# Second attention of a two-layer model: half rotation by row-swapping transfers, output halves moved to the next turn's first steps, second row of maxima turned amid the value projection

**Profile.** How to read it: one execution, slowest core, us unless ns; L and a number is a source line. 1 busy time by engine, 2 the same in 40 slices (tenths; PEclk the granted TensorE clock), 3 DMA queues, 4 the chain that set the end, 5 groups by cost and what they waited for, 6 DMA issues and landing times. The chain is left out here.

```text
span 2896.1 us, 46482 instructions
## 1 busy us (share of the span) xinstructions
PE 2567.1 (89%) x14656; PEld 1450.6 (50%) x14656; DVE 2144.4 (74%) x3564; ACT 1620.6 (56%) x2716; POOL 411.9 (14%) x544
## 2 busy tenths in 40 slices
PE   4788888888587489999999999999999969999998
PEld 2111111111554255555555555555555548888888
DVE  5999999998675689888988898888988732232232
ACT  2899999999232145555455545555555434445343
POOL 0000000000332222221122112221222000000000
PEclk7899999999898789999999999999999979999999
DMA  5411111100000100000000000000000010000000
GB/s 157 93 34 34 27 22 33 33 16 1 8 1 9 43 21 21 10 20 20 20 10 20 20 20 10 20 20 20 14 16 20 1 66 5 5 5 5 5 5 8
DMA packets 37991, 66.48 MB, mean 23 GB/s; under 512 B 4957, under 2 KB 22502, under 8 KB 37386
## 3 DMA queue, kind: packets, MB, share of 16 engines
q1 hardware_dynamic: 37898, 65.24, 8.0%
HBM read 37.70 MB, written 10.49 MB: 17 GB/s over the span
## 5 line engine op out<-in xcount | busy, mean ns | idle before, releaser
L357 DVE TENSOR_REDUCE s_neg_max<-s_scores 128x1 f32<-128x1024 f32 x512 | 597.6, 1214 | 35.5 <-PE s_scores L298 28.6
L382 ACT ACTIVATE s_exps<-s_scores,s_neg_max 128x1024 f32<-128x1024 f32 x512 | 568.4, 1112 | 58.7 <-DVE s_neg_max L357 54.7
L1199 ACT ACTIVATE s_exps<-s_scoresT 128x512 f32<-128x512 f32 (+3 forms) x640 | 279.2, 466 | 264.5 <-PE s_scoresT L1081 132.9
L1287 DVE TENSOR_REDUCE s_max<-s_scores 128x1 f32<-128x132 f32 (+7 forms) x512 | 369.6, 751 | 43.9 <-PE s_scores L1051 39.5
L298 PE MATMUL s_scores<-s_q_stack,s_k_stack 96*128 96x512 bf16 x1024 | 314.0, 393 | 86.2 <-ACT s_exps L382 49.6
L1327 DVE TENSOR_TENSOR s_exp_sum<-s_exp_sum,s_exps 128x1024 f32<-128x1024 f32 (+4 forms) x384 | 343.4, 894 | 14.8 <-PE s_outT L1103 7.7
L1077 PE MATMUL s_scoresT<-s_q,s_kHH 128*128 128x512 f32 (+3 forms) x768 | 330.3, 430 | 2.3 <-ACT s_exps L1199 1.3
L1580 ACT ACTIVATE s_hT<-s_ps_h,s_b 128x512 f32<-128x512 f32 x288 | 192.9, 688 | 230.3 <-PE s_ps_h L1513 229.6
L1667 DVE SCALAR_TENSOR_TENSOR s_acc<-s_ps_o,s_gates,s_acc 128x128 f32<-128x128 f32 x256 | 72.1, 344 | 305.9 <-PE s_ps_o L1526 305.9
L312 PE MATMUL s_post_acc<-s_exps,s_v_scaled 128*32 128x512 f32 x2048 | 276.0, 612 | 22.5 <-ACT post L372 21.8
L298 PEld LDWEIGHTS s_scores<-s_q_stack,s_k_stack 96*128 96x128 bf16 x1024 | 60.7, 98 | 428.0 <-ACT s_exps L382 378.2
(11 more groups left out here) (196 smaller groups left out, 3836.4 us busy)
## 6 DMA issues: line engine op xcount, KB each, us to landing
s_h_batch<-hT SPq DMA_DIRECT2D x32, 512.0 KB, 3.3
s_q_stack<-q_parts SPq DMA_DIRECT2D x48, 192.0 KB
s_k_stack<-k_parts SPq DMA_DIRECT2D x48, 192.0 KB
s_w<-qkv_wT SPq DMA_DIRECT2D x32, 192.0 KB, 2.4
k_parts<-s_qk_parts SPq DMA_DIRECT2D x40, 128.0 KB, 2.4
q_parts<-s_qk_parts SPq DMA_DIRECT2D x24, 128.0 KB, 2.4
s_w<-w1T SPq DMA_DIRECT2D x1, 2304.0 KB, 9.0
s_w<-w2T SPq DMA_DIRECT2D x1, 2304.0 KB
```

The costliest lines, as they stand in the source:

```text
L357: nc.vector.tensor_reduce(nm[:, u % RING, h:h + 1], ps[n % RING][:], AX, ALU.max, negate=True).then_inc(max_ready, 1)
L382: nc.scalar.activation(e[:, u % RING, h, :], ps[n % RING][:], ACT.Exp, bias=nm[:, u % RING, h:h + 1], accum_out=den[:, u % RING, h:h + 1]) ...
L1199: nc.scalar.activation(out[:, 0:n_q], stp[r][:, 0:n_q], ACT.Exp, scale=SCALE).then_inc(st_free, 1)
L1287: last = nc.vector.tensor_reduce(dst, src, AX, ALU.max)
```

**Old kernel.**

| what | value |
|---|---|
| time, median of 3 (range) | 2903.02 us (2899.24 to 2903.97) |
| profiled execution: its own time, its span | 2898.47 us, 2896.1 us |
| PE / DVE / ACT / POOL busy in the span | 89% / 74% / 56% / 14% |
| one turn, stretch 1900.00 to 1941.00 (41.00 us): PE, DVE, ACT, POOL busy | 39.78, 36.16, 21.80, 8.55 us |
| granted TensorE clock in that stretch | 1.00 |
| sums at the end of a turn to the next turn's first transposed scores | 1940.83 to 1941.84 us |
| 128x1024 shuffle on DVE / sine multiply on POOL, mean | 1313 / 2911 ns |
| 64x1024 copy on ACT, mean | 1053 ns |
| output projection of one half on PE (8 matmuls) | 1.11 us |
| PE in 1902 to 2262 us: waits for the last maxima before the turn of the row | 5.8 us, 8 times |

**Task.**

```python
def rotate_half(x):
    x1 = x[..., ::2]
    x2 = x[..., 1::2]
    return jnp.stack((-x2, x1), axis=-1).reshape(x.shape)
def apply_rope(t):
    ...
    return t * cos + rotate_half(t) * sin
h = rms_norm(x, norm_weight)
q, k, v = jnp.split(h @ w_qkv.T, 3, axis=-1)          # then split into heads
q = apply_rope(q)
k = apply_rope(k)
k = jnp.concatenate([pm, k], axis=2)
v = jnp.concatenate([pm, v], axis=2)
scores = jnp.einsum('bhid,bhjd->bhij', q, k) * scale   # masked causally
attn = jax.nn.softmax(scores, axis=-1)
out = jnp.einsum('bhij,bhjd->bhid', attn, v)
...
return out @ w_out.T
```

**Change tried.**

- Copy and transfers: ScalarE copies each projected q and k tile from PSUM to SBUF (`raw`), which releases the PSUM tile. Two transfers for each tile then write its rows with neighbours exchanged into the sine operand (`swapped`). VectorE's cosine product out of PSUM and its shuffle are gone, and so is GpSimd's sine product.
- Products: VectorE makes both, in place in SBUF: q's cosine at step 5, k's sine at 10, k's cosine at 11, q's sine at 12. Both sums of the rotation come at step 13, where q's was at 7.
- Output: both halves of a pair are normalised and projected two turns behind, at steps 0 and 2 and at steps 1 and 4. Before, the first half was done one turn behind, at steps 9 and 11, and the second at steps 1 and 3.
- Row: the second row of maxima is turned between the fourth and the fifth tile of the value projection, where it was turned ahead of it.
- Since q and k tiles are released by ScalarE's copy, their uses are no longer counted in `sa_free`; a second ring (`sav`) counts the rest.

```diff
-    SUMS_AT, NORM_AT, OUT_AT = 7, (9, 1), (11, 3)
-    STACKS_AT = {0: [(0, 0)], 1: [(0, 1)], 2: [(1, 1), (0, 2)], 3: [(1, 0)], 4: [(1, 2)], 5: [(0, 3)], 6: [(1, 3)]}
+    SUMS_AT, NORM_AT, OUT_AT = 7, (0, 2), (1, 4)
+    STACKS_AT = {0: [(0, 0)], 1: [(0, 1)], 2: [(0, 2), (1, 1)], 3: [(1, 0)], 4: [(1, 2)], 5: [(0, 3)], 6: [(1, 3)]}
...
-    SIN_AT, ROPE_AT = 6, (7, 13)
+    RAW_AT = {1: 0, 3: 1}
+    COS_AT, SIN_AT, ROPE_AT = {5: 0, 11: 1}, {12: 0, 10: 1}, 13
+    RECIP_AT = 0
...
+            def swapped(n, t):
+
+                sp.wait_ge(raw_done, n * 2 + t + 1)
+                for a in range(2):
+                    sp.dma_start(sh[t][a::2, :], t1[t][1 - a::2, :]).then_inc(swap_done[t], 16)
+
             def body(n, p, before, ahead):
                 if n is None:
                     return
+                if ahead is not None:
+                    for t in range(2):
+                        swapped(ahead, t)
...
-            def proj_v(n, p):
+            def proj_v(n, p, between):
                 s = sa_use()
                 for t in range(NI):
+                    if t == TC:
+                        between()
...
-                    if past is not None and m == OUT_AT[1]:
-                        proj_out(past, 1)
+                    if past is not None and m in OUT_AT:
+                        proj_out(past, OUT_AT.index(m))
                     if before is not None and m == SUMS_AT:
                         sums(before, 0)
-                    if before is not None and m == OUT_AT[0]:
-                        proj_out(before, 0)
                     if n is not None and m == TURN_AT[0]:
                         max_turn(n, 0)
                     if before is not None and m >= 2:
                         pv(before, 1 - p, m - 2, uses)
-                    if n is not None and m == TURN_AT[1]:
-                        max_turn(n, 1)
+
                 if ahead is not None:
-                    proj_v(ahead, 1 - p)
+                    proj_v(ahead, 1 - p, lambda: max_turn(n, 1))
...
+            def raw(n, t, use, r):
+                act.wait_ge(sa_full, use + 1)
+                wait_if(act, rope_done, (n - 1) * 2 + t + 1)
+                nc.scalar.activation(t1[t][:], sa[r][:], ACT.Copy).then_inc(raw_done, 1)
...
-            def rotate(n, t):
-                s, use = full()
-                nc.vector.tensor_tensor(t1[t][:], s[:], rope[:, 0, :], ALU.mult)
-                nc.vector.stream_shuffle(sh[t][:], s[:], swap).then_inc(sa_free, 1)
-                return use
-
-            def sine_k(n, use):
-                dve.wait_ge(sa_free, use + 1)
-                nc.vector.tensor_tensor(sh[1][:], sh[1][:], rope[:, 1, :], ALU.mult).then_inc(sin_k_done, 1)
+            def cosine(n, t):
+
+                dve.wait_ge(swap_done[t], n * 32 + 32)
+                nc.vector.tensor_tensor(t1[t][:], t1[t][:], rope[:, 0, :], ALU.mult).then_inc(cos_done, 1)
+
+            def sine(n, t):
+                dve.wait_ge(swap_done[t], n * 32 + 32)
+                nc.vector.tensor_tensor(sh[t][:], sh[t][:], rope[:, 1, :], ALU.mult).then_inc(sin_done[t], 1)
...
-                    if ahead is not None and m in ROPE_AT:
-                        roped(ahead, ROPE_AT.index(m))
...
+                    if ahead is not None and m in SIN_AT:
+                        sine(ahead, SIN_AT[m])
+                    if ahead is not None and m in COS_AT:
+                        cosine(ahead, COS_AT[m])
+                    if ahead is not None and m == ROPE_AT:
+                        for t in range(2):
+                            roped(ahead, t)
...
-            def sine_q(n):
-
-                use, _ = sar.next()
-                wait_if(pool, kl_done, n * 2)
-                pool.wait_ge(sa_free, use + 1)
-                nc.gpsimd.tensor_tensor(sh[0][:], sh[0][:], rope[:, 1, :], ALU.mult).then_inc(sin_done, 1)
```

More of the change, by code:

```diff
@@ L836, in attention1 @@
     TURN_AT, LAST_MAX_AT = (10, 13), 12
-    SUMS_AT, NORM_AT, OUT_AT = 7, (9, 1), (11, 3)
-    STACKS_AT = {0: [(0, 0)], 1: [(0, 1)], 2: [(1, 1), (0, 2)], 3: [(1, 0)], 4: [(1, 2)], 5: [(0, 3)], 6: [(1, 3)]}
+    SUMS_AT, NORM_AT, OUT_AT = 7, (0, 2), (1, 4)
+    STACKS_AT = {0: [(0, 0)], 1: [(0, 1)], 2: [(0, 2), (1, 1)], 3: [(1, 0)], 4: [(1, 2)], 5: [(0, 3)], 6: [(1, 3)]}
     STACK_NO = {piece: k + 1 for k, piece in enumerate(x for m in sorted(STACKS_AT) for x in STACKS_AT[m])}
-    SIN_AT, ROPE_AT = 6, (7, 13)
+    RAW_AT = {1: 0, 3: 1}
+    COS_AT, SIN_AT, ROPE_AT = {5: 0, 11: 1}, {12: 0, 10: 1}, 13
+    RECIP_AT = 0
     SA_USES = 2 * (1 + 2 + 2 * len(USES) + 2)
+    SAV_USES = SA_USES - 4
     ST_USES = 2 * (2 * NB + 2 + 2)
@@ L880, in attention1 @@
         sa_full, sa_free, st_full, st_free = sem("sa_full"), sem("sa_free"), sem("st_full"), sem("st_free")
-        sin_done, rope_done, stack_done, ql_done, kl_done = sem("sin_done"), sem("rope_done"), sem("stack_done"), sem("ql_done"), sem("kl_done")
+        rope_done, stack_done, ql_done, kl_done = sem("rope_done"), sem("stack_done"), sem("ql_done"), sem("kl_done")
         m_done, pv_done, add_done = sem("m_done"), sem("pv_done"), sem("add_done")
@@ L884, in attention1 @@
         vpm_done = sem("vpm_done")
-        sin_k_done = sem("sin_k_done")
+        raw_done, cos_done, sin_done = sem("raw_done"), sem("cos_done"), [sem("sin_done0"), sem("sin_done1")]
+        swap_done = [sem("swap_done0"), sem("swap_done1")]
         with nc.Block() as prep:
@@ L1005, in _ @@
                 load_w(p, p)
+            for t in range(2):
+                swapped(0, t)
             pairs(sp, body, (st,))
@@ L1009, in _, with sa_use @@
         def _(pe):
[L1010 to L1014, removed]
+            sar, sav, str_ = Ring(TURNS - 1, SA_USES), Ring(TURNS - 1, SAV_USES), Ring(TURNS - 1, ST_USES)
+            freed = [(sa_free, 0), (sa_free, 0)]
+            def sa_use(raw=None):
+                _, r = sar.next()
+                wait_if(pe, *freed[-2])
+                freed.append((sa_free, sav.next()[0] + 1) if raw is None else (raw_done, raw))
                 return sa[r]
@@ L1023, in proj_qk @@
                 pe.wait_ge(w_ready[p], n // 2 * 32 + 32)
-                s = sa_use()
+                s = sa_use(n * 2 + t + 1)
                 for c in range(2):
@@ L1129, in body @@
             def body(n, p, before, ahead):
+                if before is not None:
+                    freed[:] = [(sa_free, sav.count() - 1), (sa_free, sav.count())]
                 uses = {}
@@ L1150, in body @@
                         pv(before, 1 - p, m - 2, uses)
-                    if n is not None and m == TURN_AT[1]:
-                        max_turn(n, 1)
                 if ahead is not None:
-                    proj_v(ahead, 1 - p)
+                    proj_v(ahead, 1 - p, lambda: max_turn(n, 1))
+                elif n is not None:
+                    max_turn(n, 1)
                 if before is not None:
@@ L1157, in body @@
                 if n is None:
-                    proj_out(before, 1)
+                    for c in range(2):
+                        proj_out(before, c)
             for t in range(2):
                 proj_qk(0, 0, t)
-            proj_v(0, 0)
-            pairs(pe, body, (sar, str_))
+            proj_v(0, 0, lambda: None)
+            pairs(pe, body, (sar, sav, str_))
         @block.scalar
         def _(act):
-            st = Ring(TURNS - 1, ST_USES)
+            st, sar = Ring(TURNS - 1, ST_USES), Ring(TURNS - 1, SA_USES)
             def stacks(n, p, h, part):
@@ L1186, in exps @@
                 if j == 0:
-                    wait_if(act, oT_done, n * 2 + c - 1)
                     out = esum[c][:, h, :]
@@ L1218, in reciprocals @@
                 nc.scalar.activation(rec[c][:], rec[c][:], ACT.Exp, scale=-1.0).then_inc(rec_done, 1)
+            def raw(n, t, use, r):
+                act.wait_ge(sa_full, use + 1)
+                wait_if(act, rope_done, (n - 1) * 2 + t + 1)
+                nc.scalar.activation(t1[t][:], sa[r][:], ACT.Copy).then_inc(raw_done, 1)
             act.preload_act_table_set("natural_log_exp_and_others")
             def body(n, p, before, ahead):
+                qk_uses = []
+                if ahead is not None:
+                    qk_uses.append(sar.next())
+                if second(before) is not None:
+                    sar.next()
+                if ahead is not None:
+                    qk_uses.append(sar.next())
+                for _ in range((2 * len(USES) if n is not None else 0) + (second(before) is not None) + (ahead is not None)):
+                    sar.next()
                 for m in range(NB):
@@ L1226, in body @@
                             use = exps(before, h, m)
-                    if m == 0 and second(before) is not None:
+                    if m == RECIP_AT and second(before) is not None:
                         reciprocals(1, use)
@@ L1231, in body @@
                         reciprocals(0, logarithms(before, 0))
```

(69 more changed lines are left out.)

**Predicted.** TensorE was taken to set the pace (busy 39.78 of 41.00 us), with VectorE's late rotation delaying its sums: turns about 0.8 us longer, 25 us over 31 turns, plus some 3 us of opening, gave 2930 us, range 2902 to 2950.

**After the run.** About level: a run takes 0.27% more time than it did.

The changed kernel took 2908.3 us (median of 15 runs, 2902.5 to 2914.8), beside 2899.55 us for the kernel before (15 runs). The ratio is 1.0027, 95% interval 1.0018 to 1.0036: 0.27% slower, 8.8 us by the medians. The forecast was 27 us slower.

A forecast was written before the change was run, and what follows sets the result against it.

The forecast's parts named there:

- the first gap: Steady turn of the second attention: TensorE's wait of about 0.4 us before an output projection, for the old shuffle, should go.
- VectorE's chain at the end of the turn: From the scores to the last sums: 5.7 us of VectorE work plus three rotation multiplies of 1.23 us, about 9.1 us.
- TensorE reaches those scores 0.65 us later in the turn: Scores ahead of VectorE's last reductions: 1.1 us of projection moved ahead of them, 0.45 us of waiting gone.
- the opening: Start of the second attention: nothing hides copy, transfer and multiplies, which adds some 3 us.
- the row turned amid the projection: Second row of maxima, within the value projection: gains nothing, since the sums behind it wait for VectorE anyway.
- The way to the other side: Turn's end: VectorE runs further ahead, both gaps vanish (1.1 us a turn, 34 us), about 2872 us; chance of faster 0.16.
- both gaps: TensorE's waits in a steady turn: about 0.4 us before an output projection, 0.7 us before the last row of maxima.

**Why the prediction had the direction and the mechanism of the turn right and the size wrong.**

**Main cause of the outcome.** The change puts VectorE's sine multiply of q (1.22 us) ahead of the last additions of a turn. TensorE, which sets the pace, then stands for 1.15 us in every turn before the sums that need those additions. That outweighs what the change saves elsewhere, and the steady turn grew from 41.07 to 41.60 us. Moving that one multiply behind the additions left 0.14 us of the wait: turn 40.60 us, time 2876.86 us against 2906.99 us for the changed kernel on the same chip and 2900.93 us for the kernel before. So the rest of the change together is worth 24 us to the good, and the place of this multiply costs 30 us. The 30 us is 31 turns of 1.0 us. Of the 24 us, the turns give 15 (31 times 0.47); most of the others go with a higher granted clock, as below.

**Step: the first gap goes, since the output projections move early.** Half right. The wait ahead of an output projection was 0.41 us a turn and is still 0.24 in most turns: it no longer waits for a shuffle, but for maxima to release the PSUM tile.

**Step: VectorE's chain at the end of the turn decides, 9.1 us from the plain scores that are reduced at 772 columns to the sums.** Right in kind, and close: 1943.08 to 1952.02 is 8.94 us. The kernel before also had 8.94 us between these two points (1931.89 to 1940.83), with an output projection there and 0.73 us of idle TensorE. After, TensorE has 0.77 us less to do in the stretch and stands idle for 1.50 us (0.35 + 1.15), which makes the same sum by chance. With the sine multiply behind the additions the stretch took 7.92 us (1925.97 to 1933.89), and the rest of the turn was the same to 0.02 us.

**Step: TensorE reaches those scores 0.65 us later in the turn (1.1 us of projection more, 0.45 us of waiting less).** Mis-sized: 0.49 us. From the turn's first transposed scores to them it took 31.17 us before (1900.72 to 1931.89) and 31.66 us after (1911.42 to 1943.08). The projections of q and k show the parts, before and then after:

```profile
1903.51 1.94 PE L1026 MATMUL s_scores<-s_h_batch,s_w 128*128 128x512 f32 x4
1905.96 1.94 PE L1026 MATMUL s_scores<-s_h_batch,s_w 128*128 128x512 f32 x4
```

```profile
1914.21 1.94 PE L1046 MATMUL s_scores<-s_h_batch,s_w 128*128 128x512 f32 x4
1915.98 1.05 PE L1147 MATMUL s_scores<-s_out_w,s_oT 128*128 x8
1917.55 1.94 PE L1046 MATMUL s_scores<-s_h_batch,s_w 128*128 128x512 f32 x4
```

The output projection between them took 0.89 us (3.34 less 2.45) instead of 1.1, and the way from the k projection to the scores became 0.40 us shorter (25.93 to 25.53) instead of 0.45. The two sizes together, 0.16 here and 0.16 in the chain, make this turn 0.49 us longer, where 0.8 was forecast; on the mean of the steady turns it is 0.53 us. Over 29 turns the profile shows 15.4 us (1206.47 - 1191.09), or 16.4 us for 31, instead of the 25 us forecast.

**Step: the opening adds 3 us, and nothing is given back elsewhere.** Wrong, and this is the second part of the miss in size. From the first projection to the first row copy the changed kernel took 33.65 us, the kernel before 33.2: 0.5 us more, and the first turn is 0.4 us shorter. The 3 us had no row behind it. At the other end, the last turn went from 43.04 us to 41.28 (39.74 in a second profile), and from its end to the first work of the last block it took 39.0 and 38.1 us, where it was 41.0. Together 3.7 us came back, and 6.2 in the second profile. That leaves 11.7 and 9.7 us from the first projection to the last block.

What came back goes with the granted clock, which the forecast put at nothing. In the last turn it was 0.88 before, and 0.96 and 1.00 in the two profiles after. Over whole runs the mean clock had a median of 0.954 in the 25 runs of the kernel before and of 0.958 in the 25 of the changed kernel. Among runs of mean clock 0.957 the kernel before took 2892.93 us (one run) and the changed kernel 2909.0 to 2911.2 us (six): 16 to 18 us more, which is what 31 turns of 0.53 us make. Within either kernel 0.001 of mean clock goes with about 2 us, so 0.004 is worth some 8 us, an estimate. The forecast of 27 us thus becomes 16.4 us of turns, next to nothing for the opening and some 8 us given back, beside 8.8 us measured. The turns are read from traces; the share of the clock fits the lists of runs, but no run changes the clock alone, and why the changed kernel is granted more of it stays open.

**Step: the row turned amid the projection gains nothing.** Right. With the row turned ahead of the projection again, the turn stayed at 41.60 us; TensorE then stood for 1.44 us before the row and 0.16 before the sums. But with the sine multiply behind the additions, the same move of the row is worth 26.2 us (2903.02 against 2876.86 us, turn 41.40 against 40.60). Two changes that take turns at covering the same wait can't be priced one by one.

**The way to the other side** was named as VectorE far enough ahead to close both gaps, 2872 us. The changed kernel isn't there, but with one multiply moved it nearly is, at 2876.86 us, with 0.35 us still waited before the row and some of the gain from the clock. The chance of 0.16 for that was fair only as long as the order of VectorE's instructions was in doubt, and the diff fixed it.

**Transfers and copies.** They don't pace the turn. With all of them in place and one multiply moved, the kernel is 0.87% faster than before. ScalarE's busy time rose from 217.94 to 237.28 us in ten turns of 410.81 and 416.08 us. The row-swapping transfers land 2.3 us (median) after issue, and the first multiply that uses them comes some ten microseconds after that (issue from 1917.23, q's cosine multiply at 1929.94). The Trainium skill, "DMA: Bandwidth & Descriptors", section "Anatomy of one DMA", gives a fixed part of about 2.0 us and bytes over 436e9 for the rest, for transfers issued by GpSimd; by that a 256 KB transfer would take 2.6 us, an estimate from the page. The trace's 2.3 us for transfers issued by SyncE is a little less. Hiding such a transfer needs only an issue a few steps ahead, as here.

**What to carry to other kernels.**

When work is moved onto an engine that isn't the bottleneck, its total matters less than where in the turn it stands: list what each instruction delays until the pacing engine's next wait. Here VectorE had 14.1 us less to do in ten turns, and the kernel was slower, for one multiply whose result nobody needs before the next turn, put ahead of an addition that TensorE waits for. Release the pacing engine first, and do the work for the next turn behind it. In a pipelined kernel, price the first and the last turn from their own rows, and put the mean clock beside each time before a difference of a few microseconds is explained by the program.

**What the runs showed of the hardware.**

- The last attention turn ran at granted clock 0.88 in the profile of before, 0.96 and 1.00 in two profiles of the changed kernel; TensorE was busy for 40.78 of 43.04, 37.21 of 41.28 and 35.68 of 39.74 us. The falls stand behind waits. Before, TensorE was busy for 2.56 of the 4 us from 2272 to 2276, and then the granted clock was 0.50 (1.2 GHz) from 2276 to 2284 and 1.00 (2.4 GHz) again from 2286. In the first profile of the changed kernel TensorE was busy for 2.14 of the 4 us from 2296 to 2300, and the clock was 0.50 from 2300 to 2302. In the second the same wait of 1.86 us, with 2.14 us busy from 2300 to 2304, brought no fall. So a fall can follow such a wait and does not always. What decides it was not tested.
- In all timed runs the mean clock of the kernel before was 0.952 to 0.958 and of the changed kernel, in 25 runs, 0.956 to 0.961. In each kernel, the faster runs are mostly those with the higher clock (2901.94 us at 0.961, 2910.72 us at 0.957). More waits in the turns don't explain the difference: the kernel with the multiply moved waits least of all (7.1 us of TensorE idle in ten turns, 11.5 us before) and was also above the kernel before, at 0.957 to 0.960.
- The steady turns of the changed kernel, but for the first and the last of them, repeat within 0.02 us of their mean in one execution, and the mean differs by 0.02 us between two executions (41.60 and 41.62 us), while the program's time spreads over 9 to 12 us. A turn read from one trace thus resolves 0.1 us, which is 3 us of program time; the 95% interval from 15 runs of each kernel is 5 us wide.
